# Second layer of a two-layer attention kernel: four value items ahead of the first scores, and the last value item in two halves around the fourth step's transposes

### What is the reference?

```python
# reference, layer 1, cut; c = 512, n = 1024, 64 rows in Wq and Wk
q = jnp.einsum('dc,bcn->bnd', Wq, xf) + bq
k = jnp.einsum('dc,bcn->bdn', Wk, xf) + bk[:, None]
atten = jax.nn.softmax(jnp.einsum('bnd,bdm->bnm', q, k), axis=-1)
v = jnp.einsum('dc,bcn->bdn', Wv, xf) + bv[:, None]
res = jnp.einsum('bcj,bij->bci', v, atten)
out = res.reshape(b, c, h, w) * gamma + x
```

### What was edited?

On TensorE, value item 3 goes ahead of scores 0; in the loop over the first four steps the value item goes ahead of the transposes; and item 7 is cut after two of its four tiles of channels, with the transposes of step 3 between the halves. ScalarE's and VectorE's lists are put in an order that goes with it: two exps ahead of the loop, exp `t + 2` in round `t` (before, exp `t + 1`), and exp 5 ahead of the copy of the sums.

```diff
--- before.py
+++ after.py
@@ -868,15 +868,19 @@
                     v_hi(b, 0)
                     v_hi(b, 1)
                     v_hi(b, 2)
+                    v_hi(b, 3)
                     exp(b, 0)
-                    for t in range(UNIT):
+                    exp(b, 1)
+                    for t in range(UNIT - 1):
+                        v_hi(b, t + 4)
                         probs_hi(b, t)
-                        v_hi(b, t + 3)
-                        exp(b, t + 1)
+                        exp(b, t + 2)
+                    probs_hi(b, UNIT - 1)
                     v_hi(b, V_ITEMS - 1)
+                    exp(b, UNIT + 1)
                     bc_copy(b, 0)
                     for t in range(UNIT, L1_STEPS):
-                        if t < LAST:
+                        if UNIT < t < LAST:
                             exp(b, t + 1)
 
                         for k in SPLITS[t - UNIT]:
@@ -965,18 +969,18 @@
                     v_lo(b, 0)
                     v_biased(b, 2)
                     v_lo(b, 1)
+                    v_biased(b, 3)
+                    v_lo(b, 2)
                     row_max(b, 0)
-                    v_lo(b, 2)
-                    for t in range(UNIT):
-                        v_biased(b, t + 3)
-                        if t == 0:
-                            row_max(b, 1)
+                    v_lo(b, 3)
+                    row_max(b, 1)
+                    for t in range(UNIT - 1):
+                        v_biased(b, t + 4)
                         probs_lo(b, t)
-                        if t == UNIT - 1:
-                            inverse_sums(b, 0)
-                        v_lo(b, t + 3)
-                        if t < UNIT - 1:
-                            row_max(b, t + 2)
+                        v_lo(b, t + 4)
+                        row_max(b, t + 2)
+                    probs_lo(b, UNIT - 1)
+                    inverse_sums(b, 0)
                     v_biased(b, V_ITEMS - 1)
                     v_lo(b, V_ITEMS - 1)
                     row_max(b, UNIT + 1)
@@ -1005,14 +1009,15 @@
                                                     start=(k == 0 and n == 0), stop=(k == KC - 1 and n == 2))
                     last.then_inc(qk_ready, 1)
 
-                def values(b, i):
-                    if i >= 2:
+                def values(b, i, k_tiles=range(KC)):
+                    if i >= 2 and k_tiles[0] == 0:
                         pe.wait_ge(v_tmp_done, b * V_ITEMS + i - 1)
-                    for k in range(KC):
+                    for k in k_tiles:
                         for n, (h, w) in enumerate(THREE):
                             last = nc.tensor.matmul(ps[:, O_BANK + i % 2, :], xs[h][:, k, i * P:(i + 1) * P], wv[w][:, k, :],
                                                     start=(k == 0 and n == 0), stop=(k == KC - 1 and n == 2))
-                    last.then_inc(v_ready, 1)
+                    if k_tiles[-1] == KC - 1:
+                        last.then_inc(v_ready, 1)
 
                 def scores(b, t):
                     if t >= 2:
@@ -1073,16 +1078,18 @@
                     pe.wait_ge(qk_lo_done, b * HALVES + 1)
                     values(b, 1)
                     values(b, 2)
+                    values(b, 3)
                     pe.wait_ge(consts_in, 64)
                     pe.wait_ge(stacked, b * 96 + 96)
                     scores(b, 0)
-                    values(b, 3)
                     scores(b, 1)
-                    for t in range(UNIT):
+                    for t in range(UNIT - 1):
+                        values(b, t + 4)
                         transposes(b, t)
-                        if t < UNIT - 1:
-                            scores(b, t + 2)
-                        values(b, t + 4)
+                        scores(b, t + 2)
+                    values(b, V_ITEMS - 1, range(KC // 2))
+                    transposes(b, UNIT - 1)
+                    values(b, V_ITEMS - 1, range(KC // 2, KC))
                     scores(b, UNIT + 1)
                     outputs(b, 0, range(KT // 2))
                     sums_across(b, 0)
```

### Where does the old version spend its time?

How to read it: one execution, slowest core, us unless ns; L and a number is a source line. 1 busy time by engine, 2 the same in 40 slices (tenths; PEclk the granted TensorE clock), 3 DMA queues, 4 the chain that set the end, 5 groups by cost and what they waited for, 6 DMA issues and landing times. The chain is left out here.

```text
span 2740.2 us, 35182 instructions
## 1 busy us (share of the span) xinstructions
PE 2658.1 (97%) x11776; PEld 1881.7 (69%) x11776; DVE 1851.4 (68%) x2574; ACT 944.9 (34%) x1163; POOL 1070.7 (39%) x453
## 2 busy tenths in 40 slices
PE   6999999999999999999999999999979999999999
PEld 5665765676586567657655766676558888888887
DVE  5688479658847874885688479658865655566555
ACT  2343144225313431441343144224433432234322
POOL 0486078328805850881387078318800000000000
PEclk9999999999999999999999999999989999999999
DMA  3662544265245435532653445255342222312232
GB/s 136 176 146 70 177 126 106 85 195 136 67 154 155 118 100 169 123 93 101 192 129 87 154 131 123 85 184 132 76 159 73 77 80 80 103 61 80 65 103 77
DMA packets 141067, 321.03 MB, mean 117 GB/s; under 512 B 22544, under 2 KB 23184, under 8 KB 140944
## 3 DMA queue, kind: packets, MB, share of 16 engines
q1 hardware_dynamic: 136848, 319.18, 40.8%
q10 hardware_dynamic: 4096, 0.27, 0.1%
HBM read 178.60 MB, written 100.66 MB: 102 GB/s over the span
## 5 line engine op out<-in xcount | busy, mean ns | idle before, releaser
L267 POOL TENSOR_TENSOR acc<-acc,pt 128x1024 f32<-128x1024 f32 x384 | 912.7, 2377 | 30.1
L446 DVE TENSOR_REDUCE half_max<-ps 128x1 f32<-128x512 f32 x1024 | 700.9, 691 | 113.2 <-PE ps L582 106.5
L297 ACT ACTIVATE pt<-ps 128x1024 f32<-128x1024 f32 x512 | 522.8, 1025 | 412.0 <-PE ps L599 412.0
L267 POOL TENSOR_TENSOR acc<-pt 128x1024 f32<-128x1024 f32 x64 | 153.3, 2396 | 872.1 <-ACT pt L297 872.1
L618 PE MATMUL ps<-pt,v_sb 128*64 128x512 f32 x2048 | 451.1, 593 | 0.0
L582 PE MATMUL ps<-k_st,q_hh 128*128 128x512 f32 x1024 | 408.9, 406 | 17.9 <-DVE half_max L446 15.6
L598 PE MATMUL ps<-q_hh,k_st 128*128 128x512 f32 x1024 | 408.5, 399 | 4.3 <-ACT pt L297 4.3
L599 PE MATMUL ps<-q_lx,k_hx 65*128 65x512 f32 x1024 | 406.2, 397 | 0.0
L618 PEld LDWEIGHTS ps<-pt,v_sb 128*64 128x64 f32 x2048 | 145.7, 137 | 289.1 <-issue 267.9
L568 PE MATMUL ps<-ho,wqkv_hi 128*128 128x512 f32 x1024 | 315.6, 390 | 0.0
L582 PEld LDWEIGHTS ps<-k_st,q_hh 128*128 128x128 f32 x1024 | 191.7, 187 | 126.2 <-DVE half_max L446 39.1
(11 more groups left out here) (104 smaller groups left out, 3202.8 us busy)
## 6 DMA issues: line engine op xcount, KB each, us to landing
q_hh<-q_hi_scratch SPq DMA_DIRECT2D x128, 256.0 KB, 6.0
ho<-o_stage SPq DMA_DIRECT2D x128, 256.0 KB, 3.5
xb<-x SPq DMA_DIRECT2D x36, 512.0 KB, 7.0
x_res<-x_scratch SPq DMA_DIRECT2D x66, 256.0 KB, 2.8
q_hi_scratch<-pt SPq DMA_DIRECT2D x64, 256.0 KB, 2.1
q_lo_scratch<-pt SPq DMA_DIRECT2D x64, 256.0 KB, 2.5
k_hi_scratch<-pt SPq DMA_DIRECT2D x64, 256.0 KB, 2.3
k_lo_scratch<-pt SPq DMA_DIRECT2D x64, 256.0 KB, 2.8
```

What stands on the lines that cost most here:

```text
L267: nc.gpsimd.tensor_tensor(sums, pt[:, 0, :] if j == 1 else sums, pt[:, j, :], ALU.add).then_inc(acc_done, 1)
L297: nc.scalar.activation(pt[:, t, :], ps[:, bank:bank + 2, :].rearrange("p a n -> p (a n)"), ACT.Exp).then_inc(exp_done, 1)
L446: nc.vector.tensor_reduce(half_max[:, t, half:half + 1], ps[:, half, :], AX_X, ALU.max, negate=True).then_inc(max_done, 1)
```

### How fast was the old version?

| | before |
|---|---|
| median of 3 runs | 2740.86 us (2737.79 to 2741.35) |
| profiled execution: its time | 2741.97 us |
| profiled execution: span | 2740.2 us |
| mean granted TensorE clock | 0.996 |
| TensorE matmul busy (PE) | 2658.1 us, 97% |
| VectorE busy (DVE) | 1851.4 us, 68% |
| ScalarE busy (ACT) | 944.9 us, 34% |

### What happened to the run time?

About level: a run takes 0.41% more time than it did.

The kernel after takes 2751.63 us (median of 6 runs, 2750.47 to 2755.55), the kernel before 2741.49 us in 6 runs on the same chips: a ratio of 1.0041, 95% interval [1.0028, 1.0054]. It is slower by 10.1 us. The profiled execution took 2751.63 us, its span is 2749.8 us, and the mean granted TensorE clock is 0.996 as before.

A forecast was written before the change was run, and what follows sets the result against it. TensorE was taken as full apart from one wait per image, then held up by a 5.3 us ring. Per image 2.7 + 0.3 - 1.4 = 1.6 us more, 13 in all: 2740.9 + 13 = 2754 us, range 2742 to 2763.

The forecast's parts named there:

- The covered wait: TensorE ahead of the first scores: the moved value item covers the wait for copied keys, saving 1.4 us per image.
- The prediction's other side: Strongest opposite case: ring shorter than its rows, first steps' slack absorbs it, eight waits vanish, 2729.4 us; chance faster 0.12.
- The ring: ScalarE and VectorE: exp, copies, subtractions, row maximum, next exp wait in a circle, 5.3 us a step against TensorE's 4.5.
- Where TensorE waits: TensorE between first scores and outputs: waits some 2.7 us per image, first at the fourth transposes, then at the outputs.
- The halved item: TensorE, last value item cut in two: brings the fourth transposes 1.4 us earlier, where the wait then starts.
- Exp 5 ahead of the copy of the sums: ScalarE order: adds an estimated 0.3 us per image before the fifth transposes.

### Why was the prediction right?

It said 2754 us (2742 to 2763), slower; 2751.63 us were measured, 10.1 us more than before. The main cause of the 10.1 us is the new order of ScalarE's and VectorE's calls. It closes a ring between the two engines, a path of calls that wait for one another from round to round, of 5.30 us per step, where TensorE's step takes 4.5, so that TensorE waits 2.3 us per image for the subtracted probabilities, more than the wait that the earlier value item covers. With the exp put back to one step behind the row maximum, and ScalarE's copy of the probabilities put ahead of its copy of the values, TensorE's and VectorE's orders being those of the change, both waits for the subtractions were gone and the kernel took 2732.09 us, 0.9975 [0.9965, 0.9984] of the kernel before.

**The covered wait.** TensorE was said to save about 1.4 us per image ahead of the first scores, where it waited for the copied keys. That wait (8.7 us in 7 waits over layer 1) is gone. What it is worth shows in the kernel of 2732.09 us, in which nothing else ends much later: image to image falls from 87.87 us in the mean to 86.57, 1.3 us, so the size was near. But the wait stood in seven of the eight images, and the prediction counted eight: 8 x 1.4 = 11.2 us, where the traces have about 9 (7 x 1.3) and the times 6.6 (4.4 to 9.6 by the interval). The prediction's other side took 11.5 us for the same eight waits.

**The ring.** It was summed from six rows of the kernel before as 5.3 us a step, with exp 1 starting at 4.4 us after the first scores, exp 4 at 20.3 and the outputs at 22.8. The trace after has 5.30, 4.39, 20.30 and 22.85. Durations and hand-over times read in the old order held in the new one. The passes named for exp 1 add up to 4.2 us only; the 0.2 us that were added without a word are there in the trace after, in which VectorE's first pass starts 0.20 us after the first scores.

**Where TensorE waits.** Said: first at the fourth transposes, then at the outputs, some 2.7 us in all. Found: 1.03 and 1.31 us of idle time in the image looked at, and from first scores to first outputs 2.56 us more than in the kernel of 2732.09 us (22.85 against 20.29).

**The halved item.** The prediction let it only move the wait, by bringing the fourth transposes 1.4 us forward. So it is: with the last value item in one piece, the outputs start 22.84 us after the first scores, with all of the wait in one piece of 2.67 us. That kernel took 2758.20 us (1.0061 of before against 1.0041 for the change), and its trace shows most of the difference: in three of its eight images the granted clock fell behind that piece, 4.6 us in all. Nothing in the prediction spoke of that.

**The terms that were mis-sized.** Exp 5 ahead of the copy of the sums was to cost 0.3 us per image at the fifth transposes, an estimate without rows. No run shows such a wait: first outputs to fifth transposes went from 5.93 to 6.03 us, and 0.09 of that is the slow first pair of matmuls after the idle time (starts 0.32 apart, then about 0.23); in the kernel of 2732.09 us, which has exp 5 at the same place, it is 5.94. The sum without the term is 8 x (2.7 - 1.4) = 10.4 us, where 10.1 were measured. Image by image the traces say the same: from 87.87 to 89.23 us in the mean, 1.4 us each, for the seven images that had the wait for the keys; the first image, which had none but waits for its loads, goes from 94.71 to 94.79 us only. That is 9.6 us by the traces, so the count of eight images is a small second error.

**What was not seen.** There is a second ring of 4.80 us, through value sum and value copy instead of exp. It was hidden behind the longer one and did not touch the forecast of the change; but putting the exp alone back one step behind gave 2739.04 us and not the 2731 that the first ring's theory called for, and the row maximum moved ahead of the value subtraction, which should have shortened the ring to 4.70 us a step, left 4.80 and gave 2740.95 us.

Left open: the two runs that open the first ring or both change only ScalarE's list; which other orders do as well was not tried. In which images the clock falls behind the wait of 2.67 us was seen in one profile alone.

### What carries over to other kernels?

When calls of two engines that hand work to each other are reordered, add up each closed path through both program orders, per step, and compare it with the step of the engine that bounds; busy shares do not show it (VectorE was busy 67% of the span here, and both engines sat idle in each round). Look for the second longest ring too, since opening the longest buys only the difference: here 5.30 to 4.80 us, with TensorE at 4.5. An operation that uses the result of its own round closes a ring; moved one round behind, it opens it at no cost in work.

### What did the runs show of the hardware that was not expected?

In the kernel with the last value item in one piece, a single TensorE wait of 2.67 us per image was followed in three of eight images by matmuls at 0.43 us from start to start instead of 0.23, with a mean granted clock of 0.63 to 0.66 over 4.4 us, and cost 1.4 to 1.6 us each time. The change, with about the same idle time in two pieces of 1.0 and 1.3 us and work between them, shows no such stretch behind any of these 16 waits, and neither does the kernel before behind its seven waits for the copied keys, the longest 2.0 us. The start of layer 1, where the first value item waits for the low part of its weights, shows both again: the wait was 3.72 us in the kernel before, with a clock of 0.51 over the 4.0 us from 2034 on, and 2.69 us in the kernel with the exp put back one step, with 0.57 over the 4.0 us from 2036.5 on; in the kernel of 2732.09 us it was 2.13 us, and the clock stayed at 1.00. The two distances are the clock's two levels: the Trainium skill ("TensorE: Matmul & The Clock Gate", section "Wait — 56ns, not 53.3ns?") gives 426.7 ns from start to start for 512 columns at 1.2 GHz and 215.7 ns at 2.4 GHz. The 0.43 us agree; at the full clock the traces here have 0.227 us, a little more than the Trainium skill gives. So an idle stretch of a given length can cost more in one piece than in two.
